# Last stage: two limit compares on GpSimd instead of VectorE, and rows loaded four images ahead

**Profiler page.** The page is one execution under the profiler, slowest core; times in us unless marked ns, Lnnn a source line. Parts: engine busy times, 40 slices in busy tenths (PEclk is TensorE's granted clock), DMA queues, the critical chain, the costliest instruction groups (busy, mean ns, idle before and its releaser), DMA issues.

```text
span 2528.3 us, 39680 instructions
## 1 busy us (share of the span) xinstructions
PE 1841.9 (73%) x8630; PEld 980.0 (39%) x8631; DVE 1491.3 (59%) x5297; ACT 1018.1 (40%) x1718; POOL 999.4 (40%) x1180
## 2 busy tenths in 40 slices
PE   0387776777766753999898894988888865899823
PEld 0344333333333422444444442544444442444412
DVE  2765554555554643667666674555555535777768
ACT  0433232333323322666566663344333323555411
POOL 0002344323343343556555565133333333566510
PEclk9788888788887976999999997888888877999955
DMA  9200101001010013222222222111111003222134
GB/s 270 77 17 26 35 32 34 29 26 34 31 34 30 18 40 87 68 68 66 65 65 67 68 70 59 52 52 50 50 50 50 16 19 89 67 71 70 39 117 149
DMA packets 180058, 148.98 MB, mean 59 GB/s; under 512 B 19303, under 2 KB 161823, under 8 KB 179961
## 3 DMA queue, kind: packets, MB, share of 16 engines
q1 hardware_dynamic: 153336, 98.05, 13.9%
q0 software_dynamic: 26624, 49.93, 5.9%
HBM read 76.00 MB, written 77.34 MB: 61 GB/s over the span
## 4 chain that ended last, share of the span: by engine, by line
PE 42%; DVE 17%; another core or an unknown queue 16%; issue 10%; ACT 9%; SPq 2%; DMA 1%; ACTq 1%; POOL 1%; DVEq 0%; POOLq 0%
PE banks L694 9%; PE banks L696 8%; PE banks L695 8%; PE banks L895 7%; PE banks L689 5%; ACT work L983 3%; PE banks L707 3%; SPq L407 1%; DVE small L1289 1%; ACT work L1090 1%; DVE small L1174 1%; DVE work L1683 1%; ACT work L1076 1%; DVE work L1790 1%
## 5 line engine op out<-in xcount | busy, mean ns | idle before, releaser
L609 POOL DMA_INDIRECT ffn_rows<-work x448 | 461.7, 1031 | 359.8 <-issue 202.9
L588 POOL DMA_INDIRECT slot_rows<-work,small x384 | 387.1, 1008 | 542.4 <-DVE small L1461 420.7
L689 PE MATMUL banks<-small,work 128*128 128x128 f32 x1920 | 283.6, 295 | 288.7 <-ACT work L983 93.6
L689 PEld LDWEIGHTS banks<-small,work 128*128 128x128 f32 x1920 | 238.9, 152 | 370.8 <-issue 195.9
L895 PE MATMUL banks<-work 128*128 128x512 f32 x576 | 301.7, 671 | 0.9 <-DVE work L1730 0.9
L694 PE MATMUL banks<-work,wb_h 128*128 128x512 f16 x648 | 249.9, 386 | 34.3 <-DVE work L1683 19.4
L1667 DVE TENSOR_TENSOR work<-work 128x512 f16<-128x512 f32 x376 | 261.2, 695 | 13.1
L695 PE MATMUL banks<-work,wb_h 128*128 128x512 f16 x648 | 249.1, 384 | 0.0
L696 PE MATMUL banks<-work,wb_l 128*128 128x512 f16 x648 | 249.0, 384 | 0.0
L694 PE MATMUL banks<-work,wa_h 128*128 128x512 f16 x576 | 241.5, 419 | 3.6 <-ACT work L1014 3.3
L1683 DVE SCALAR_TENSOR_TENSOR work<-banks,small,work 128x512 f32<-128x512 f32 x216 | 159.8, 749 | 140.7 <-ACT work L1090 114.0
(11 more groups left out here) (243 smaller groups left out, 2913.1 us busy)
## 6 DMA issues: line engine op xcount, KB each, us to landing
work<-slot_rows SPq DMA_DIRECT2D x112, 264.0 KB
work<-ffn_rows SPq DMA_DIRECT2D x48, 512.0 KB, 4.3
ffn_rows<-small SPq DMA_DIRECT2D x32, 256.0 KB, 3.7
work<-in_x SPq DMA_DIRECT2D x16, 512.0 KB, 3.3
out_image<-work SPq DMA_DIRECT2D x16, 512.0 KB, 2.6
ffn_rows<-work POOLq DMA_INDIRECT x448
slot_rows<-work,small POOLq DMA_INDIRECT x384
slot_rows<-small SPq DMA_DIRECT2D x17, 264.0 KB, 4.0
```

The source lines that it names most:

```text
L588: pool_e.indirect_dma_start(slots, bass.IndirectOffsetOnAxis(ap=slot_i[:, row_buffer(p, i, k), tt:tt + 1], axis=0), rows[row_buffer(p, i, ...
L609: pool_e.indirect_dma_start(dst, bass.IndirectOffsetOnAxis(ap=idg[old.v][:, qq, 0:1].bitcast(I32), axis=0), yt[old.u][:, qq, :], None, bou ...
L689: last = pe.transpose(dst[:, tt * P:(tt + 1) * P], x, ident)
```

**Starting point.**

| what | value |
| --- | --- |
| time, median of 3 runs | 2527.03 us (2522.65 to 2544.27) |
| the profiled execution's own time | 2530.09 us |
| its span | 2528.3 us |
| first load of the last stage issued at | 2417.40 us |
| VectorE busy in the last stage, 2452.90 to 2490.00 us | 34.18 of 37.10 us |
| TensorE, ScalarE, GpSimd busy in the same stretch | 11.80, 6.14, 0.00 us |
| what the transfers moved in the same stretch | 170 GB/s |
| a load of 512 KB, issue to landing, median | 3.9 us |
| a store of 512 KB, issue to landing, median | 2.6 us |

**Task.**

```python
y = y_tok.reshape(B, L, D)
y = jnp.nan_to_num(y, nan=0.0, posinf=10000.0, neginf=-10000.0)
...
t = t + _L1_ffn_ref(_ln_t(t), ...)
x = _from_tokens(t, x)        # (B, L, C) -> (B, C, H, W)
```

**Change tried.** The two compares with the largest float, each with its multiplication by 1e4, are issued by GpSimd into two pairs of buffers (`above`, `below`). A semaphore tells VectorE when they are there. VectorE does the third test first and drops the waits between the operations that moved. The loaded rows have four buffers instead of two; they lie in weights of the first feed-forward block, which is over by then. The load of an image waits for the image four before it, and a store is issued four steps behind the load.

```diff
-        zf = [tF([PIX]) for _ in range(2)]
-        rep = tF([PIX])
-        nn = tF([PIX])
+        zf = [x[:, 0:2 * PIX].bitcast(F32) for x in (wb1_h, wb1_l, wb3_h, wb3_l)]
+        above = [tF([PIX]) for _ in range(2)]
+        below = [tF([PIX]) for _ in range(2)]
...
-                    if some(nxt.b - 1):
-                        sp.wait_ge(sem("F_added"), nxt.b - 1)
+                    if some(nxt.b - 3):
+                        sp.wait_ge(sem("F_added"), nxt.b - 3)
...
-                old = i + (-2)
+                old = i + (-4)
...
+            def limits(i):
+                if live(i, IMAGES):
+                    pool_e.wait_ge(rows_loaded(i.v), i.w * 16 + 16 * (TILES1 // 4 + 1))
+                    if some(i.b - 1):
+                        apart(pool_e)
+                        pool_e.wait_ge(sem("F_added"), i.b - 1)
+                    apart(pool_e)
+                    pool_e.tensor_scalar(above[i.u], zf[i.v], FLT_MAX, 1e4, ALU.is_gt, ALU.mult)
+                    pool_e.tensor_scalar(below[i.u], zf[i.v], -FLT_MAX, 1e4, ALU.is_lt, ALU.mult).then_inc(sem("F_limits"), 1)
+
+            sweep(pool_e, IMAGES, limits, per=4)
...
-                z = zf[i.u]
-                dve.wait_ge(sem(f"F_loaded{i.u}"), i.h * 16 + 16)
+                z, rep = zf[i.v], above[i.u]
+                dve.wait_ge(rows_loaded(i.v), i.w * 16 + 16 * (TILES1 // 4 + 1))
                 if some(i.b):
                     dve.wait_ge(sem("F_added"), i.b)
-                dve.tensor_scalar(rep, z, FLT_MAX, 1e4, ALU.is_gt, ALU.mult).then_inc(sem("dve_steps"), 1)
-                dve.wait_ge(sem("dve_steps"), L.step())
-                dve.tensor_scalar(nn, z, -FLT_MAX, 1e4, ALU.is_lt, ALU.mult).then_inc(sem("dve_steps"), 1)
-                dve.wait_ge(sem("dve_steps"), L.step())
-                dve.tensor_tensor(rep, rep, nn, ALU.subtract).then_inc(sem("dve_steps"), 1)
-                dve.wait_ge(sem("dve_steps"), L.step())
-                dve.tensor_scalar(finite, z, 0.0, 0.0, ALU.mult, ALU.is_equal).then_inc(sem("dve_steps"), 1)
+                dve.tensor_scalar(finite, z, 0.0, 0.0, ALU.mult, ALU.is_equal)
+                dve.wait_ge(sem("F_limits"), i.b + 1)
+                dve.tensor_tensor(rep, rep, below[i.u], ALU.subtract).then_inc(sem("dve_steps"), 1)
                 dve.wait_ge(sem("dve_steps"), L.step())
                 apart(dve)
                 dve.copy_predicated(rep, finite, z).then_inc(sem("dve_steps"), 1)
```

More of the change, by code:

```diff
@@ L184, in sem, with rows_loaded @@
             return sems[name]
+        def rows_loaded(v):
+            return sem(f"D_xt_loaded{v}")
         tokens = sb("tokens", [P, NT, C])
@@ L520, in final @@
                 if live(nxt, IMAGES):
-                    if some(nxt.b - 1):
-                        sp.wait_ge(sem("F_added"), nxt.b - 1)
+                    if some(nxt.b - 3):
+                        sp.wait_ge(sem("F_added"), nxt.b - 3)
                     src = back1[bass.ds(nxt.b * PIX, PIX), :]
-                    sp.dma_start(zf[nxt.u].rearrange("p (t c) -> p t c", t=TPI),
-                                 src.rearrange("(t p) c -> p t c", p=P)).then_inc(sem(f"F_loaded{nxt.u}"), 16)
-                old = i + (-2)
+                    sp.dma_start(zf[nxt.v].rearrange("p (t c) -> p t c", t=TPI),
+                                 src.rearrange("(t p) c -> p t c", p=P)).then_inc(rows_loaded(nxt.v), 16)
+                old = i + (-4)
                 if live(old, IMAGES):
@@ L530, in final @@
                     sp.dma_start(dst, ocm[old.u]).then_inc(sem(f"F_stored{old.u}"), 16)
-            sweep(sp, IMAGES, final)
+            sweep(sp, IMAGES, final, per=4)
+            for b in range(IMAGES + 2, IMAGES + 4):
+                final(Img(b // 4, b % 4, 4))
             for u in range(2):
@@ L1795, in f_step @@
                                   rep.rearrange("p (t c) -> p t c", t=TPI), ALU.add).then_inc(sem("F_added"), 1)
-            sweep(dve, IMAGES, f_step, L, 10)
+            sweep(dve, IMAGES, f_step, L, 8, per=4)
 _INS = ['x', 'L0_conv_router_w1', 'L0_conv_router_b1', 'L0_conv_router_w2', 'L0_conv_router_b2', 'L0_conv_expert_w',
```

**Outcome.** Slower: a run takes 1.8% more time than it did.

The changed kernel took 2572.51 us as the median of 10 runs, where the kernel before took 2526.58 us: a ratio of 1.0183, with a 95% interval of 1.0149 to 1.0216, or 46 us slower.

A forecast was written before the change was run, and what follows sets the result against it. VectorE was taken to bound the last stage at 6.30 us per image. Taking turns with GpSimd, 4.44 + 2 x 1.35 + 0.3 = 7.4 us, 18 us more over 16 images; forecast 2542 us, range 2512 to 2562 us.

The forecast's parts named there:

- VectorE bounds the stage before, and the earlier loads alone buy nothing: Last stage: VectorE's six operations per image set the 6.30 us period; transfers, TensorE and ScalarE fit inside it.
- A compare costs GpSimd 1.2 to 1.6 us, half of an addition of two tiles or a little more: Last stage: each moved compare reads one tile, so about half of 2.35 us, up to 1.6 us for two arithmetic steps.
- the 1.35 us in the sum: Time per GpSimd compare in the last stage's predicted period, counted twice per image; the estimates ran from 1.2 to 1.6 us.
- GpSimd, at under 3.2 us per image, is not the limit: Last stage: GpSimd's work on the moved compares, under 3.2 us per image, does not set the period.
- The two engines take turns for whole operations: Last stage: VectorE's remaining 4.44 us per image and GpSimd's compares exclude each other, so their times add.
- whole turns: VectorE and GpSimd each wait out the other's operation, read from excesses of about 1.0 and 1.4 us in another stage.
- A period of 7.4 us, so 18 us more: Last stage: 4.44 + 2 x 1.35 + 0.3 us per image, 1.1 us more than before, 18 us over 16 images.
- Slower rather than faster: Whole kernel: forecast 2542 us; slower by over 1% given 0.25, within 1% 0.62, faster by over 1% 0.13.
- The free overlap: Rival, last stage: compares slip beside VectorE unblocked, period 4.8 us, end near 2503 us; faster by over 1% given 0.13.

**Why the prediction was wrong.**

The main cause of the loss is the length of the compare on GpSimd. A compare with its multiplication over a tile of 128 x 1024 takes 3.63 us there, with at most one addition of VectorE beside it, where VectorE takes 0.69 us. Two of them for every image run back to back, so GpSimd sets the period of the last stage: 8.79 us instead of 6.30 us. With GpSimd's two operations kept beside VectorE but changed to a compare alone (3.23 us) and two multiplications (1.65 us), the period was 6.14 us. With the compares put back on VectorE and the earlier loads kept, the kernel took 2490.55 us beside 2493.76 us for the kernel before on the same chip. The forecast was 2542 us with a range of 2512 to 2562 us; the time was 2572.51 us.

- **VectorE bounds the stage before, and the earlier loads alone buy nothing.** Right: with both compares on VectorE and only the loads issued earlier, the ratio to the kernel before was 0.9984 (0.995 to 1.0019) and the period 6.25 us.
- **A compare costs GpSimd 1.2 to 1.6 us, half of an addition of two tiles or a little more.** This is the step that failed. It measured 3.63 us, 2.7 times the 1.35 us in the sum. The estimate halved the 2.35 us of an addition of two tiles because a compare reads one, and allowed little for the arithmetic. With two multiplications instead of a compare and a multiplication, the same tiles took 1.05 us, less than the estimate; a compare without a multiplication took 3.2 us beside VectorE. The Trainium skill, GPSIMD Engine Reference, section 4.1 Engine selection, has additions, multiplications and maxima of one input at roughly line rate on GpSimd. The 1.05 us of the two multiplications, about 1 ns for each of the 1024 elements in a partition, agree with that; the compare, at 3.63 us, is far from it.
- **GpSimd, at under 3.2 us per image, is not the limit.** Wrong by the same term: 2 x 3.63 us and issue make 7.41 us, which is what the period was when VectorE had only its addition left. That is 1.11 us per image above the period before, with hardly any work left on VectorE.
- **The two engines take turns for whole operations.** Wrong for the compares. The engines do hold each other up, but a compare holds VectorE only for its first part. With one compare on GpSimd and the other on VectorE, whole turns would have given 5.13 + 3.63 = 8.8 us per image; it was 6.33 us, and the ratio of the times to the kernel before was 1.0005 (0.9976 to 1.0034). What the rows show is this: a GpSimd operation that starts while VectorE runs waits for that operation to end, and the next VectorE operation then takes some 0.6 to 0.9 us longer, after which the two run side by side. In the changed kernel the first compare of an image takes 4.67 us instead of 3.63 us, as it starts with 1.18 us of VectorE's subtraction left, and the second mostly 4.0 to 4.2 us. This is the other part of the loss: 8.79 - 7.41 = 1.38 us per image, which counts because GpSimd, with its long compares, sets the period. The predicated copy takes 1.90 us instead of 1.29 us, which costs nothing there, as VectorE then waits 3.52 us for GpSimd. The Trainium skill, SBUF — State Buffer, section Summary: rules for kernel authors, has whichever of the two starts second blocked until the first has finished, when VectorE has two inputs in SBUF and the GpSimd operation reads SBUF. By that rule VectorE's addition could not have ended at 2411.43 us inside a compare that ran from 2409.32 to 2412.95 us, as it did; the measurement decides.
- **A period of 7.4 us, so 18 us more.** It was 8.79 us, 2.49 us more than before. Over 15 steps that is 37.4 us, and 6.3 us come from the first image, which had no term in the sum: its subtraction waits for two compares of 4.02 and 3.64 us, where two of 0.69 us stood. Together 43.7 us, against 43.8 us between the last stages of the two profiles and 46 us between the medians. (By the prediction's own 18 us the forecast would have been 2545 us; it was 2542 us, and the prediction gives no reason.)
- **Slower rather than faster.** The sign came out right, though slower by over 1% had been given only 0.25, but not for the reason that the sum gives, so part of it is luck. The free overlap that would have brought the period down to 4.8 us did not come. But with GpSimd's second operation shortened to 1.65 us, so that GpSimd waited for VectorE, the mutual hold-up made VectorE's four operations 5.89 us long instead of 4.44 us, and the period was 6.14 us, not above the 6.30 us of before. So there the hold-up alone did not make the last stage slower; the length of the compares did in the changed kernel.

The trace of the kernel before shows where whole turns came from. In the second convolution block GpSimd adds two tiles while VectorE multiplies:

```profile
1682.96 2.34 POOL L632 TENSOR_TENSOR work<-work 128x1024 f32<-128x1024 f32 x1
...
1683.77 1.94 DVE L1730 TENSOR_TENSOR work<-small 128x384 f32<-128x384 f32 x1
```

The multiplication, 0.56 us in the median, waited out nearly the rest of the addition, as the prediction read it. In the same way the beginning of a GpSimd operation, less its own wait, and the extra length of the VectorE operation beside it give how long VectorE is held (estimates from the rows): 2.2 us of the 2.34 us of this addition, 0.9 us of the 1.05 us of two multiplications, and 0.9 us of the 3.63 us of a compare. So in these rows the hold goes by the tiles that GpSimd reads, and the length of its operation by the arithmetic. The prediction took both to be one number.

What stays open is what GpSimd does in the 3.63 us of a compare, and why a compare lets VectorE go after its first 0.9 us; no run here looks inside one.

**What to carry to other kernels.**

An operation that moves to another engine is priced by a row of that operation on that engine; a row of an addition says little about a compare, since here the arithmetic and not the tile made 3.63 us out of 1.05 us. Then add what the two engines take from each other: here a GpSimd operation of one tile made the VectorE operation behind it 0.6 to 0.9 us longer, or waited 0.4 to 1.0 us itself. That is as much as the 0.69 us that the move saved, so a short VectorE operation moved to GpSimd brought hardly anything even where GpSimd was not the limit: the period was 6.33 us with one moved, and 6.14 us with two whose arithmetic had been changed, against 6.30 us. A new engine in a chain also has to be counted once for the first item, which nothing hides.

**What the runs showed of the hardware.**

- On GpSimd a compare and a multiplication over 128 x 1024 float32 took 3.63 us, a compare alone 3.2 us beside VectorE (about 2.8 us without the wait, an estimate: it starts with 0.5 us of a VectorE operation left, which made a compare of 3.63 us some 0.4 us longer), two multiplications 1.05 us. On VectorE the compare with its multiplication took 0.69 us.
- GpSimd and VectorE ran side by side for most of a compare. VectorE was held up only near the compare's start, by 0.84 us for a compare of 0.69 us, 0.76 us for an addition of 1.23 us, and 0.6 us for a predicated copy of 1.29 us. A GpSimd addition of two tiles held it for nearly its whole length: a VectorE multiplication of 0.56 us beside it took 1.94 us.
- A GpSimd operation that started while VectorE ran waited for it: a compare that started with 1.18 us of a subtraction left took 4.67 us instead of 3.63 us.
